# An LSTM-like recurrence in parallel sweeps: order of the products within a step, and two pairs of PSUM banks for the inputs of the first gates

## What was changed

TensorE's order in a step becomes: banks 0, 1 and 2 with the first half of h, then banks 0, 1 and 2 with the second half, then bank 3 with both halves, then 4 and 5 as before. Banks 0 and 1 are used in even steps, and banks 6 and 7 take their place in odd steps. VectorE's copies move: the inputs of the first half's gates are copied one step ahead, at the step's start, into the other pair; the copy into banks 2 and 3 is split in two, the one for bank 2 between the two halves of h, the one for bank 3 after the second. The names `k.PS` and `XG` are the PSUM banks and the gates' inputs in SBUF; `first` is 0.

```diff
+        def sums(n, g, count=1):
+            at = g + 6 * (n % 2) if g < 2 else g
+            return k.PS[:, at:at + count, 0:NC]
...
-                for n in range(steps):
-                    e.wait_ge(stepped, 9 * n if n > 0 else 1)
-                    product(n, 0, 4, 0)
-                    product(n, 1, 0, 0)
-                    if n > 0:
-                        e.wait_ge(stepped, 9 * n + 1)
-                    product(n, 0, 4, 1).then_inc(gated, 1)
-                    product(n, 1, 0, 1).then_inc(gated, 1)
-                    e.wait_ge(stepped, 9 * n + 2)
-                    for b, row in ((2, 5), (3, 1)):
-                        product(n, b, row, 0)
-                        product(n, b, row, 1).then_inc(gated, 1)
...
+                def product(n, g, y):
+                    return e.matmul(sums(n, g)[:, 0, :], V[:, y, (4, 0, 5, 1, 2, 3)[g], :], self.old_h(n)[:, y, :],
+                                    start=False, stop=y == 1, skip_group_check=True)
+
+                for n in range(first, first + steps):
+                    r = n - first
+                    e.wait_ge(stepped, 10 * r - 1 if r > 0 else 2)
+                    product(n, 0, 0)
+                    product(n, 1, 0)
+                    if r > 0:
+                        e.wait_ge(stepped, 10 * r)
+                    product(n, 2, 0)
+                    if r > 0:
+                        e.wait_ge(stepped, 10 * r + 1)
+                    product(n, 0, 1).then_inc(gated, 1)
+                    product(n, 1, 1).then_inc(gated, 1)
+                    product(n, 2, 1).then_inc(gated, 1)
+                    if r > 0:
+                        e.wait_ge(stepped, 10 * r + 2)
+                    product(n, 3, 0)
+                    product(n, 3, 1).then_inc(gated, 1)
+                    e.wait_ge(acted, 9 * r + 1)
+                    for g in (4, 5):
+                        product(n, g, 0)
+                        product(n, g, 1).then_inc(gated, 1)
...
-                inputs(0, 0)
-                inputs(0, 1)
-                for n in range(steps):
-                    if n > 0:
-                        e.wait_ge(stepped, 9 * n + 1)
+                inputs(first, 0, 0, 2)
+                inputs(first, 2, 2, 2)
+                for n in range(first, first + steps):
+                    r = n - first
+                    if r > 0:
+                        e.wait_ge(acted, 9 * r - 6)
+                    inputs(n + 1, 0, 0, 2)
+                    if r > 0:
+                        e.wait_ge(stepped, 10 * r + 1)
                     e.tensor_tensor(t1[:, :, :], self.old_h(n), self.old_c(n), ALU.mult).then_inc(stepped, 1)
                     state(n, 0)
-                    inputs(n + 1, 0)
                     state(n, 1)
                     output(n, 0)
+                    inputs(n + 1, 2, 2)
                     output(n, 1)
-                    inputs(n + 1, 1)
+                    inputs(n + 1, 3, 3)
```

More of the change, by code:

```diff
@@ L1943, in run @@
                                              self.ft)
-        steps = sweeps * L
+        first, steps = 0, sweeps * L
+        def sums(n, g, count=1):
+            at = g + 6 * (n % 2) if g < 2 else g
+            return k.PS[:, at:at + count, 0:NC]
         with k.block() as block:
@@ L1947, in _ @@
             def _(e):
-                for b in range(6):
+                for b in range(8):
                     e.matmul(k.PS[:, b, 0:NC], V[:, 0, 0, :], k.ident[:, 0:NC], start=True, stop=True)
@@ L1963, in _ @@
             def _(e):
-                def product(n, b, row, y):
-                    return e.matmul(k.PS[:, b, 0:NC], V[:, y, row, :], self.old_h(n)[:, y, :], start=False,
-                                    stop=y == 1, skip_group_check=True)
-                for n in range(steps):
-                    e.wait_ge(stepped, 9 * n if n > 0 else 1)
-                    product(n, 0, 4, 0)
-                    product(n, 1, 0, 0)
-                    if n > 0:
-                        e.wait_ge(stepped, 9 * n + 1)
-                    product(n, 0, 4, 1).then_inc(gated, 1)
-                    product(n, 1, 0, 1).then_inc(gated, 1)
-                    e.wait_ge(stepped, 9 * n + 2)
-                    for b, row in ((2, 5), (3, 1)):
-                        product(n, b, row, 0)
-                        product(n, b, row, 1).then_inc(gated, 1)
[L1980 to L1983, removed]
@@ L1984, in _ @@
-                e.wait_ge(stepped, 9 * steps + 7)
+                def product(n, g, y):
[22 more added lines that the diff above has]
+                        product(n, g, 1).then_inc(gated, 1)
@@ L1985, in _ @@
+                e.wait_ge(stepped, 10 * steps + 7)
                 e.transpose(k.PS[0:1, 7, 0:128], df[:, 2:3], k.ident[:, :]).then_inc(gated, 1)
@@ L1988, in _, with gate @@
             def _(e):
-                def gate(n, b, row):
-                    e.wait_ge(gated, 6 * n + b + 1)
-                    e.activation(Gt[:, row, :], k.PS[:, b, 0:NC],
+                def gate(n, g, row):
+                    e.wait_ge(gated, 6 * (n - first) + g + 1)
+                    e.activation(Gt[:, row, :], sums(n, g)[:, 0, :],
                                  ACT.Tanh if row >= 4 else ACT.Sigmoid).then_inc(acted, 1)
                 def state(n, x):
-                    e.wait_ge(stepped, 9 * n + 5 + 3 * x)
+                    e.wait_ge(stepped, 10 * (n - first) + 6 + 2 * x)
                     e.activation(t3[:, x, :], self.new_c(n)[:, x, :], ACT.Tanh).then_inc(acted, 1)
-                for n in range(steps):
-                    if n > 0:
-                        e.wait_ge(acted, 9 * n - 1)
-                    e.activation(k.PS[:, 4:6, 0:NC], XG[:, n % L, 4:6, :], ACT.Copy).then_inc(acted, 1)
+                for n in range(first, first + steps):
+                    if n > first:
+                        e.wait_ge(acted, 9 * (n - first) - 1)
+                    e.activation(sums(n, 4, 2), XG[:, n % L, 4:6, :], ACT.Copy).then_inc(acted, 1)
                     gate(n, 0, 4)
@@ L2012, in _, with inputs @@
             def _(e):
-                def inputs(n, x):
-                    e.tensor_copy(k.PS[:, 2 * x:2 * x + 2, 0:NC], XG[:, n % L, 2 * x:2 * x + 2, :]).then_inc(stepped, 1)
+                def inputs(n, g, row, count=1):
+                    e.tensor_copy(sums(n, g, count), XG[:, n % L, row:row + count, :]).then_inc(stepped, 1)
                 def state(n, x):
-                    e.wait_ge(acted, 9 * n + 3 + 2 * x)
+                    e.wait_ge(acted, 9 * (n - first) + 3 + 2 * x)
                     e.tensor_tensor(t2[:, x, :], Gt[:, x, :], Gt[:, 4 + x, :], ALU.mult).then_inc(stepped, 1)
-                    e.wait_ge(stepped, 9 * n + 4 + 3 * x)
+                    e.wait_ge(stepped, 10 * (n - first) + 5 + 2 * x)
                     e.tensor_tensor(self.new_c(n)[:, x, :], t1[:, x, :], t2[:, x, :], ALU.add).then_inc(stepped, 1)
                 def output(n, x):
-                    e.wait_ge(acted, 9 * n + 7 + 2 * x)
+                    e.wait_ge(acted, 9 * (n - first) + 7 + 2 * x)
                     e.tensor_tensor(self.new_h(n)[:, x, :], Gt[:, 2 + x, :], t3[:, x, :],
                                     ALU.mult).then_inc(stepped, 1)
-                inputs(0, 0)
-                inputs(0, 1)
-                for n in range(steps):
-                    if n > 0:
-                        e.wait_ge(stepped, 9 * n + 1)
+                inputs(first, 0, 0, 2)
+                inputs(first, 2, 2, 2)
+                for n in range(first, first + steps):
+                    r = n - first
[4 more added lines that the diff above has]
+                        e.wait_ge(stepped, 10 * r + 1)
                     e.tensor_tensor(t1[:, :, :], self.old_h(n), self.old_c(n), ALU.mult).then_inc(stepped, 1)
                     state(n, 0)
-                    inputs(n + 1, 0)
                     state(n, 1)
                     output(n, 0)
+                    inputs(n + 1, 2, 2)
                     output(n, 1)
-                    inputs(n + 1, 1)
+                    inputs(n + 1, 3, 3)
                 h = [b[:, :, 1:NC] for b in (self.H[(sweeps + 1) % 2], self.H[sweeps % 2])]
@@ L2041, in _ @@
                 nb = NC - 1
-                e.wait_ge(stepped, 9 * steps + 2)
+                e.wait_ge(stepped, 10 * steps + 1)
                 e.tensor_tensor(t1[:, :, 0:nb], h[1], h[0], ALU.subtract).then_inc(stepped, 1)
                 e.tensor_tensor(t2[:, :, 0:nb], c[1], c[0], ALU.subtract).then_inc(stepped, 1)
-                e.tensor_copy(HS[:, L - 1, :, :], self.new_h(steps - 1))
-                e.wait_ge(stepped, 9 * steps + 4)
+                e.tensor_copy(HS[:, L - 1, :, :], self.new_h(first + steps - 1))
+                e.wait_ge(stepped, 10 * steps + 4)
                 e.tensor_reduce(df[:, 0:1], t1[:, :, 0:nb], AX.XY, ALU.max,
@@ L2050, in _ @@
                                 apply_absolute_value=True).then_inc(stepped, 1)
```

(4 more changed lines are left out.)

## What the kernel has to compute

```python
xi = xt @ U_i + b_i          # and xf, xg, xo in the same way
def step(carry, xs):
    h, c = carry
    xi_t, xf_t, xg_t, xo_t = xs
    i_t = jax.nn.sigmoid(xi_t + h @ V_i)
    f_t = jax.nn.sigmoid(xf_t + h @ V_f)
    g_t = jnp.tanh(xg_t + h @ V_c)
    o_t = jax.nn.sigmoid(xo_t + h @ V_o)
    c_new = h * c + i_t * g_t
    h_new = o_t * jnp.tanh(c_new)
    return ((h_new, c_new), h_new)
(_, _), hs = lax.scan(step, (h0, c0), (xi, xf, xg, xo))
```

## The kernel as it stood

| what | value |
|---|---|
| device time, three runs | 4426.43, 4427.2 and 4434.28 us, median 4427.2 us |
| span of the profiled execution | 4428.4 us (its own time is not listed apart from the three runs) |
| TensorE matmuls over the span | 3565.7 us busy, 81% |
| line 1965, the products of the recurrence | 5400 matmuls (225 steps of 24), 688.5 us busy |
| window 2088 to 2851 us, which holds the recurrence's steps | 763 us; TensorE 688.5, VectorE 579.9, ScalarE 506.4 us busy; granted clock 1.00 |

### Its profile

How to read it: one execution, slowest core, us unless ns; L and a number is a source line. 1 busy time by engine, 2 the same in 40 slices (tenths; PEclk the granted TensorE clock), 3 DMA queues, 4 the chain that set the end, 5 groups by cost and what they waited for, 6 DMA issues and landing times. The chain is left out here.

```text
span 4428.4 us, 67096 instructions
## 1 busy us (share of the span) xinstructions
PE 3565.7 (81%) x23854; PEld 3126.7 (71%) x23854; DVE 2731.7 (62%) x6799; ACT 1650.1 (37%) x4317; POOL 1259.3 (28%) x1266
## 2 busy tenths in 40 slices
PE   4677874844777777998999999799999699959696
PEld 3565663643656666784888888689999599949695
DVE  6899986554888848864777777742234433353444
ACT  1345442212444444552666666621110133220131
POOL 6777751726777710000000000000000122200263
PEclk8788786976888888999999999999999799979798
DMA  5455533244555563500000000043444311153324
GB/s 157 133 159 145 159 111 106 94 108 122 143 159 143 158 163 93 149 1 15 1 1 1 1 1 1 10 130 107 121 121 135 136 38 37 34 132 111 137 72 129
DMA packets 196534, 418.05 MB, mean 94 GB/s; under 512 B 54821, under 2 KB 127659, under 8 KB 195840
## 3 DMA queue, kind: packets, MB, share of 16 engines
q1 hardware_dynamic: 135296, 250.07, 19.9%
q0 software_dynamic: 60928, 164.04, 13.2%
HBM read 329.61 MB, written 84.35 MB: 93 GB/s over the span
## 5 line engine op out<-in xcount | busy, mean ns | idle before, releaser
L825 POOL DMA_INDIRECT sb<-features,sb x850 | 836.0, 984 | 262.1 <-issue 258.2
L1965 PE MATMUL ps<-sb 128*128 128x125 f32 x5400 | 688.5, 283 | 73.8 <-DVE sb L2024 73.0
L1965 PEld LDWEIGHTS ps<-sb 128*128 128x128 f32 x5400 | 636.4, 191 | 125.8 <-DVE sb L2024 115.1
L2255 PE MATMUL ps<-sb 125*125 125x256 f16 x5000 | 569.5, 275 | 15.8 <-DVE sb L2355 15.8
L2255 PEld LDWEIGHTS ps<-sb 125*125 125x125 f16 x5000 | 556.9, 138 | 21.1 <-issue 16.0
L136 POOL IOTA sb<- 128x56 f32 (+9 forms) x30 | 5.5, 218 | 1670.3 <-POOLq L105 1585.5
L1991 ACT ACTIVATE sb<-ps 128x125 f32<-128x125 f32 x1350 | 359.8, 276 | 255.5 <-PE ps L1965 255.5
L2968 ACT ACTIVATE sb<-ps,sb 128x128 f32<-128x128 f32 x784 | 220.4, 376 | 548.5 <-PE ps L2896 548.5
L1122 PE MATMUL ps<-sb 128*125 128x260 f32 x1700 | 384.3, 385 | 8.3 <-PEq L1120 7.8
L2896 PE MATMUL ps<-sb 128*128 128x128 f32 x3136 | 383.4, 278 | 1.9 <-DVE sb L2937 1.8
L1122 PEld LDWEIGHTS ps<-sb 128*125 128x125 f32 x1700 | 317.2, 188 | 89.8 <-issue 38.7
(11 more groups left out here) (323 smaller groups left out, 5254.5 us busy)
## 6 DMA issues: line engine op xcount, KB each, us to landing
sb<-adj SPq DMA_DIRECT2D x125, 683.6 KB
neg<-sb SPq DMA_DIRECT2D x25, 683.6 KB
adj<-sb SPq DMA_DIRECT2D x25, 683.6 KB
sb<-neg SPq DMA_DIRECT2D x25, 683.6 KB
sb<-rows_y SPq DMA_DIRECT2D x30, 560.0 KB
sb<-in_L_ffn_W SPq DMA_DIRECT2D x16, 1024.0 KB, 13.0
sb<-features,sb POOLq DMA_INDIRECT x850
sb<-adj SPq DMA_DIRECT2D x125, 79.3 KB
```

The lines of the kernel that those rows point to most:

```text
L825: e.indirect_dma_start(hgs[i % 4][:, w, :], None, k.HR, indirect(ids[i % 3][:, w:w + 1])).then_inc(*hg_in[i % 4].by(16))
L1965: return e.matmul(k.PS[:, b, 0:NC], V[:, y, row, :], self.old_h(n)[:, y, :], start=False, stop=y == 1, skip_group_check=True)
L2255: m = e.matmul(self.k.PS[0:P, v % 2, 0:D], self.ads[v % self.RING][:, j * P:j * P + P], part[:, j, :], start=j == 0 and x == 0, stop=j == ...
```

## A guess before measuring

TensorE was taken to bound each 3.38 us step (3.06 us matmuls, 0.32 us idle). Removing 0.10 to 0.13 us, part coming back, left 0.09 us, 225 times: 20 us less, 4407 us, between 4395 and 4423 us.

## Timing with the edit

The edit saved 0.57% of the run time.

The changed kernel takes 4401.85 us (median of four runs, 4398.63 to 4404.55) against 4426.82 us before (median of four). The ratio is 0.9943, with a 95% interval of 0.9929 to 0.9957: 25 us faster, between 19 and 31 us. The profiled execution took 4404.55 us, its span is 4402.2 us.

A forecast was written before the change was run, and what follows sets the result against it.

The forecast's parts named there:

- the pause, with the slow start behind it: TensorE's step, behind the fourth matmul: two more matmuls ahead should remove this loss, 0.10 to 0.13 us a step.
- the part of the gain that the prediction took to come back: ScalarE's chain: first gates end 0.09 us later, tanh stays or slips, the gate releasing h gains only 0.02 to 0.10 us.
- The forecast of 0.09 us a step, 20 us: Whole recurrence: net gain of 0.09 us a step, 225 times, 20 us less, giving 4407 us.
- TensorE's whole train of 24 matmuls: Recurrence step: TensorE's 24 matmuls, 3.06 us, plus 0.32 us idle until h's first half, bound the step at 3.38 us.
- VectorE's copies fit its idle time: VectorE in the step: the moved copies fit into its idle time; no size was given.
- The way to a slower kernel that the prediction named: ScalarE's in-order chain becomes the limit; later first gates push tanh, gate, h back 0.05 us: 4438 us; slower by over 0.2%: 0.07.

## Review

### Why the prediction was right, and which step missed

The main cause of the gain is that TensorE no longer pauses within a step for the second half of h. Before, its 24 float32 matmuls of a step filled 3.06 us, with a pause behind the fourth matmul; with bank 2's first product going ahead they fill 2.94 us. Putting only the old order of the products back, with all else as changed, gave 4426.63 us, the time before; taking the pause out of the kernel before, by letting the two sums that waited (banks 0 and 1) read the first half of h in place of the second, gave 4404.28 us, the time of the changed kernel (4401.85 us).

- The reading that the pause, with the slow start behind it, costs 0.10 to 0.13 us a step and that two matmuls of useful work would cover it was right: 0.120 us a step, 27 us over 225 steps, 25 us in the device times. The trace separates what the prediction called a pause and a slow start, and shows one delay, that of a weight load. In a running train weight loads begin every 0.11 us, each 0.11 us ahead of its matmul. Before the change the fifth load waited with its product for the second half of h: it began 0.56 us into the step, where the changed kernel begins it at 0.44 us. Its matmul began with it at 0.57 us (0.55 us in the changed kernel), and the next one at 0.78 us (0.66 us): 0.02 us of delay in the first of them, 0.12 us from the next one on.
- The Trainium skill, page "TensorE: Matmul & The Clock Gate", section "Step-by-step: what each phase is for", says that TensorE pulls weight loads ahead of running matmuls while the matmuls themselves stay in program order. The trace agrees: weight loads of 192 ns hide behind matmuls that follow each other every 0.11 us, and with the old order put back a product that waits for h held up bank 2's first product behind it, though the input of bank 2 and the first half of h were already there.
- The step that missed is the part of the gain that the prediction took to come back, on the ground that the fifth gate releases h and would gain only 0.02 to 0.10 us. That gate did gain little: it starts at 2.59 us of the step instead of 2.65 us, since the tanh of c's first half, which stands ahead of it on ScalarE, did not move (2.38 us, 2.37 us before). But this gate was not what h waited for: before, it had ended 0.11 us before h started. In both kernels h starts 0.21 us behind c's second half, which stands ahead of it on VectorE and hangs on the fourth gate, and the fourth gate moved by 0.11 us, about the whole gain of a step. What bounds a step is therefore not TensorE's whole train of 24 matmuls, as the prediction had it, but the first sixteen of them, up to the fourth sum, and the 0.84 us from that gate to h; the last eight matmuls run beside this. So nothing came back: the kernel before with the pause taken out has its fifth gate at 2.54 us and still the same step, 3.261 us against 3.260 us. The forecast of 0.09 us a step, 20 us, was therefore low; 27 us by steps and 25 us by device time were measured.
- The Trainium skill, page "PSUM — Partial Sum Buffer", section "Engine vs sequencer instructions", says that VectorE's and ScalarE's queues are strictly first in, first out. The trace agrees: before, h's last operand was ready at 2505.07 us and h started at 2505.18 us, behind c's second half.
- That VectorE's copies fit its idle time was right only because of where the change puts them. With the new order, c's first half is 0.10 us later (2.05 us of the step instead of 1.95 us) and the fourth gate 0.11 us earlier. With only the copy of banks 0 and 1 put back to its place between the two halves of c, VectorE started the second half's product 0.21 us after the fourth gate had ended, a step took 3.432 us, and the kernel 4442.23 us, slower than before. With one pair of banks instead of two it was the same, 3.436 us and 4437.97 us, so the place costs the time and not the bank. The second pair lets the copy leave that place: at the step's start, where the change puts it, banks 0 and 1 are still being summed into. That follows from the order of the program; no run shows it.
- The way to a slower kernel that the prediction named, a ScalarE chain that becomes the limit as the first gates slip, exists, but one product further on: with a fourth product ahead of the second half of h the first gate slipped to 1.42 us of the step (1.20 us with three), ScalarE idled 0.24 us for c's first half, and the kernel took 4444.82 us. With three ahead the tanh had just enough room.

### What to carry to other kernels

Where an in-order engine waits in the middle of a dependent step, put work there whose operands are already present, and no more than covers the wait: here one more product ahead gained 25 us, and a second one lost 43 us against that. Moving one engine's order shifts the slots in which other engines hid their copies, so look again at what stands ahead of the critical operation on each of them; the copy that cost nothing in the old order cost 0.17 us a step in the new one. And to tell what an operation waits for, compare its start with the operation ahead of it on its own engine, not only with the end of its last operand.

### What was not expected of the hardware

A wait ahead of a product holds the product's weight load too, and so costs more than the lateness of the data alone: before, the second half of h ended 0.51 us into the step and the fifth matmul began only 0.02 us later than in the changed kernel, but every matmul behind it began 0.12 us later. Two neighbouring operations of VectorE can start closer than their lengths when neither needs the other's result: h's first half started 0.21 us behind c's second half, which lasts 0.29 us, while c's second half, which needs the product of gates ahead of it, started 0.32 us behind that.
